# Attention's two projections as split products, and a ring of three buffers for x and attention's result

## The chip, the cores and the metric

The kernel runs on one core of one Trainium2 chip. The metric is the device time of one execution in microseconds (us); for the kernel before it is the median of three runs. TensorE is called PE below, VectorE DVE, ScalarE ACT, GpSimd POOL and SyncE, which issues most of the DMAs, SP.

## The reference

Two layers over 4096 tokens (2 sequences of 2048) of 512 numbers, all in fp32. The first is a causal self-attention of one head on the normalised x, a cross-attention to 128 context rows, and a small feed-forward layer; the second is a mixture of experts.

```python
xn = layernorm(x)
a  = softmax(causal(xn Wq (xn Wk)^T / sqrt(512))) (xn Wv) + xn
h  = gamma * norm(a) + beta
c  = softmax(h Wcq (ctx Wck)^T / sqrt(512)) (ctx Wcv) + h
h  = gamma * norm(c) + beta
x1 = x + relu(gamma * norm(relu(h W1 + b1) + h) + beta)
xn = layernorm(x1)
out = x1 + shared_expert(xn) + sum of 4 of 32 routed experts(xn)   # 640 places an expert
```

Each expert is `(silu(xn w1) * (xn w3)) w2`. Of the 8 groups of 4 experts, the 4 best are kept for a token, and of these the 4 best experts.

## The kernel before, in words

Four parts follow one another. **Preparation** (`prepare`) transposes weights and forms `M = Wq Wk^T`, so that the scores are `xn M xn^T`, and the context's products. **Attention and tokens** (`attend_and_tokens`) does all that stands ahead of the experts. The **shared expert** works off 8 groups of 512 tokens in steps h and z. Then the **routed experts** (`experts`) gather their tokens by a table of slots.

The order in attention is a list of steps (`attention_order`), which every engine walks through in the same order. There are 8 groups of 512 tokens, s = 0 to 7, 4 in each sequence, and 32 tiles a of 128 queries. For each group: `x` turns the normalised x by 16 transposes on PE into banks 0 to 3, and ACT copies them to `xnT` (L1045); four `q` steps make `QM = M^T xnT` (L909, 4 fp32 products of 128x512 each) and four `v` steps make `V = xnT Wv` (L916, 4 products each), and ACT copies each result out; then `s` (scores of a tile) and `p` (probabilities times V) follow tile by tile. The last p step of an earlier tile, where it has several, is put off until between x and q. DVE takes the scores' maximum, and adds the residual: `A = O / sum + XN` (L1148).

`XNorm` loads a group of x into one of two buffers `XN` (SP, L329), takes statistics (DVE, L334), and normalises in place (L350). SP loads group g+2 after the last p of group g (L774 to L778). `A` is a ring of three other buffers; the token steps work in it.

The **token steps** carry each half group (h = 0, 1) through the layers that follow: 31 steps of one half in series (`HALF_STEPS`), and 8 for the whole group (`GROUP_STEPS`: choice of experts, `rank`, `place`, `slots`), then 128 scatters in all from POOL's queue into the slot table. A half of group g begins when the same half of group g-1 is through. `token_places` puts them between the steps above by a planner (`Clock`) with a cost for each step and engine; all engines follow the list that results. PE uses banks 6 and 7 for halves 0 and 1. `rank` counts into bank 7 (L1015), so that the first transpose of half 1 of the next group waits until DVE's `place` has read it (L968).

A product of split operands is three products of fp32r parts (`matmul`, L55 to L61): with `hi` the rounded operand (an ACT copy into an fp32r tile) and `lo` the rest (a DVE subtraction),

```python
    pe.matmul(out, lhsT[0], rhs[0], start=start, stop=False)
    pe.matmul(out, lhsT[0], rhs[1], start=False, stop=False)
    return pe.matmul(out, lhsT[1], rhs[0], start=False, stop=stop)
```

The shared and the routed experts use it already. In the profile a plain fp32 product is listed as two matmuls, and each fp32r product as one.

Of the kernel before, what the change touches and what calls it, by code (L numbers as in the profile page):

```python
# [63 lines left out]
def kernel_program(nc, x, ctx_1024, Wq, Wk, Wv, Wcq, Wck, Wcv, gamma, beta, W1, b1,  # L64
# [7 lines left out]
    with ExitStack() as keep:  # L72
# [52 lines left out]
        norm_x = XNorm(nc, keep, k["XN"], x)  # L125
# [6 lines left out]
def prepare(nc, k, norm_x, ctx_in, Wq, Wk, Wv, Wcq, Wck, Wcv, wg):  # L132

    ident, causal, M, Gc, Vc, wgT = (k[n] for n in ("ident", "causal", "M", "G", "Vc", "wgT"))
    with ExitStack() as ctx:
# [17 lines left out]
        filled, copied = sem("prep_filled"), sem("prep_copied")  # L153
# [3 lines left out]
        def _(sp):  # L157
# [6 lines left out]
            sp.dma_start(k["Wv"][:], Wv.rearrange("(c p) n -> p c n", p=P)).then_inc(loaded["Wv"], 16)  # L164
# [73 lines left out]

        @block.vector
        def _(dve):  # L240
            dve.wait_ge(const_ready, 4)
            dve.tensor_copy(k["iota"][:], iota_i[:])
            copies = [(WqT, 512), (WkT, 512), (WcqT, 512), (cxT[:], B * KC), (M[:], 512),
                      (KcT[:], B * KC), (Gc[:], B * KC)]
            for step, (dst, n) in enumerate(copies):
                dve.wait_ge(filled, step + 1)
                lo = 4 * (step % 2)
                dve.tensor_copy(dst, ps[:, lo:lo + 4, 0:n]).then_inc(copied, 1)
                if step == 5:
                    norm_x.stats(dve, 0)  # L250
# [67 lines left out]
class XNorm:  # L318


    def __init__(self, nc, stack, XN, x):
# [4 lines left out]
        self.loaded = [stack.enter_context(nc.semaphore(f"x_loaded{i}")) for i in range(2)]  # L326

    def load(self, sp, g):
        sp.dma_start(self.XN[g % 2][:], self.x_v[g]).then_inc(self.loaded[g % 2], 16)  # L329

    def stats(self, dve, g):
        dve.wait_ge(self.loaded[g % 2], 16 * (g // 2 + 1))
        for t in range(GT):
            last = dve.bn_stats(self.m["stats"][:, t, :], self.XN[g % 2][:, t, :])  # L334
# [12 lines left out]
    def norm(self, dve, g):  # L347
        dve.wait_ge(self.s["rstd_ready"], g + 1)
        for t in range(GT):
            last = dve.tensor_scalar(self.XN[g % 2][:, t, :], self.XN[g % 2][:, t, :], self.m["mv"][:, t, 0:1],  # L350
# [193 lines left out]
class Clock:  # L544
# [12 lines left out]
    def pe_time(kind, a, j=0):  # L557
# [3 lines left out]
        return {"x": 1.75, "q": 3.43, "v": 3.43, "h": 5.5, "z": 5.5}[kind]  # L561

    @staticmethod
    def dve_time(kind, a, j=0):
# [3 lines left out]
        return {"s": 0.5 + keys * 0.00104, "p": 0.9, "h": 3.0, "z": 1.4}.get(kind, 0.0)  # L568

    @staticmethod  # L570
    def act_time(kind, a, j=0):
# [3 lines left out]
        return {"x": 2.4, "q": 0.7, "v": 0.7, "p": 0.7, "h": 3.0, "z": 0.0}[kind]  # L575
# [42 lines left out]
def token_places(order):  # L618
# [13 lines left out]
    done = {}  # L632
    chains = {(g, h): [HALF_STEPS if h < 2 else GROUP_STEPS, 0, 0.0, 0] for g in range(B * G) for h in range(3)}

    def ready(g, h):
# [12 lines left out]
        if name == "turn1a" and g and h == 1:  # L648
            needs.append(("place", g - 1, 2))
# [10 lines left out]
    while chains:  # L660
# [4 lines left out]
        crosses = i == 0 or steps[i - 1][1] != who or steps[i - 1][3]  # L665
        p, end = clock.take(who, place, at + HOP * bool(crosses), cost, behind)
# [10 lines left out]
    return places  # L677


def attend_and_tokens(nc, k, ahead, norm_x, shared, shared_weights, x, W1, gamma, beta, b1, x1_dram, xn_dram, xnT_dram,  # L680
# [9 lines left out]
    places = token_places(order)  # L690
    plan = [(order[p] if p < len(order) else None, places[p]) for p in range(len(places))]

    place_of = {token: p for p, (_, tokens) in enumerate(plan) for token in tokens}
    for g in range(1, B * G):
        assert all(place_of["turn3b", g, h] < order.index(("h", g - 1, 0)) for h in range(2))
        assert place_of[f"scatter{SCATTER_STEPS - 1}", g - 1, 2] <= place_of["hot", g, 2]
        assert g < 3 or all(place_of["xn", g - 3, h] < order.index(("p", g * GT, 0)) for h in range(2))
# [6 lines left out]
    x_norm_at = {("s", (s - 1) * GT + 3, groups_of[(s - 1) * GT + 3] - 1): s for s in range(1, B * G)}  # L704

# [5 lines left out]
    with ExitStack() as ctx:  # L711
# [6 lines left out]
        XN, xnT, V, QM, probs, probsT = (k[n] for n in ("XN", "xnT", "V", "QM", "probs", "probsT"))  # L718
# [923 lines left out]
```

## Time and profile before

| what | value |
|---|---|
| median of 3 runs | 2528.41 us (2528.27 to 2529.99) |
| the profiled execution's own time | 2527.52 us |
| its span, first to last instruction | 2525.8 us |
| mean granted clock of PE | 0.994 |
| instructions | 31869 |
| HBM over the span | 123 GB/s |

The span is what the views of the trace cover; the rest of the execution's time, 1.7 us, lies around it. A row of a timeline gives the start, the time to the end of its last instruction, and the idle time of the engine before it with what ended that. Matmuls overlap: from the start of one to the start of the next is less than what one is listed with, so steps are measured from start to start.

### The profile page before, as it was taken

The numbers are of one execution on the slowest core, as the hardware profiler recorded it, in microseconds if no ns is written. First come the engines' busy times: TensorE is split into PE (matmuls) and PEld (weight loads), VectorE is DVE, ScalarE is ACT, GpSimd is POOL, SyncE is SP. The second block draws the span as 40 slices with busy tenths as digits, with TensorE's granted clock in tenths as the row PEclk, the third lists the DMA queues.
The fourth block names the chain that finished last, engine by engine and source line by source line (L and its number), as shares of the span: only waits on it lengthen the run. The fifth ranks groups of instructions, "written<-read, shape, count | busy, mean of one in ns | idle before, by whom it ended". The sixth has DMA issues, their size and how long they took to land. (4 is left out here: it accounts for less than half of the span.)

```text
span 2525.8 us, 31869 instructions
## 1 busy us (share of the span) xinstructions
PE 2471.7 (98%) x11384; PEld 1849.5 (73%) x11384; DVE 1284.8 (51%) x2363; ACT 718.6 (28%) x1145; POOL 814.5 (32%) x830
## 2 busy tenths in 40 slices
PE   7999999999999999999999999999999999999997
PEld 5455555455555555687888889899999899999987
DVE  2245655456646554644534544554555555545554
ACT  0212121122122222221223333343334333334332
POOL 1211122113131312030133444364534545345343
PEclk9999999999999999999999999999999999999999
DMA  4101111011111111132255555465555556555453
GB/s 164 49 25 50 51 34 51 17 51 37 56 34 57 35 44 63 63 125 95 89 176 167 178 177 177 151 217 158 183 168 161 193 164 195 158 161 193 147 177 111
DMA packets 141616, 290.58 MB, mean 115 GB/s; under 512 B 25574, under 2 KB 33766, under 8 KB 140512
## 3 DMA queue, kind: packets, MB, share of 16 engines
q1 hardware_dynamic: 97216, 181.91, 21.9%
q0 software_dynamic: 44320, 107.64, 13.4%
q8 instruction: 46, 0.75, 0.1%
q14 instruction: 34, 0.28, 0.0%
HBM read 233.54 MB, written 77.10 MB: 123 GB/s over the span
## 5 line engine op out<-in xcount | busy, mean ns | idle before, releaser
L59 PE MATMUL ps_exp<-xeT_hi,ew_hi 128*128 x1472 | 495.2, 336 | 0.0
L61 PE MATMUL ps_exp<-xeT_hi,ew_lo 128*128 x1472 | 485.0, 329 | 0.0
L60 PE MATMUL ps_exp<-xeT_lo,ew_hi 128*128 x1472 | 484.4, 329 | 0.0
L1464 POOL DMA_INDIRECT out<-yo,slots x160 | 220.2, 1376 | 275.2 <-DVE yo L1615 239.9
L61 PEld LDWEIGHTS ps_exp<-xeT_hi,ew_lo 128*128 128x128 f32 x1472 | 276.3, 188 | 10.2
L60 PEld LDWEIGHTS ps_exp<-xeT_lo,ew_hi 128*128 128x128 f32 x1472 | 276.8, 188 | 9.1
L59 PEld LDWEIGHTS ps_exp<-xeT_hi,ew_hi 128*128 128x128 f32 x1472 | 276.6, 188 | 8.9
L265 POOL TENSOR_SCALAR veps<-mv 128x2 f32<-128x2 f32 x64 | 30.4, 474 | 765.0 <-DVE mv L278 765.0
L1598 DVE TENSOR_TENSOR gate_e<-ps_exp,sil_e 128x320 f32<-128x320 f32 (+3 forms) x184 | 99.3, 540 | 324.8 <-ACT sil_e L1564 324.8
L952 PE MATMUL ps_att<-V,probsT 128*128 128x512 f32 x544 | 247.0, 594 | 2.5 <-ACT probsT L1039 2.5
L312 POOL DMA_INDIRECT xe<-xn,slots x165 | 162.0, 982 | 268.5 <-PE ps_exp L1474 190.3
L933 PE MATMUL ps_att<-xnT,QM 128*128 128x512 f32 (+3 forms) x640 | 244.7, 529 | 0.0
L307 DVE TENSOR_TENSOR ew_lo<-w_raw,ew_hi 128x2048 fp32r<-128x2048 f32 x98 | 223.9, 2285 | 39.8 <-ACT ew_hi L303 39.8
L1455 POOL DMA_INDIRECT yo<-out,slots x160 | 173.7, 1086 | 136.0 <-DMA out<-yo,slots 96.2
L59 PE MATMUL ps_exp<-ew_hi,ge_hi 128*128 128x512 f32 x536 | 208.8, 390 | 2.9 <-issue 2.9
L61 PE MATMUL ps_exp<-ew_hi,ge_lo 128*128 128x512 f32 x536 | 209.1, 390 | 0.0
L60 PE MATMUL ps_exp<-ew_lo,ge_hi 128*128 128x512 f32 x536 | 208.9, 390 | 0.0
L1564 ACT ACTIVATE sil_e<-ps_exp 128x320 f32<-128x320 f32 (+3 forms) x184 | 87.9, 478 | 391.6 <-PE ps_exp L61 290.7
L933 PEld LDWEIGHTS ps_att<-xnT,QM 128*128 128x128 f32 x640 | 113.8, 190 | 102.3 <-issue 94.7
L303 ACT CAST ew_hi<-w_raw 128x2048 fp32r<-128x2048 f32 x98 | 183.8, 1908 | 0.0
L875 POOL DMA_INDIRECT slot_table<-pair,slot x128 | 133.3, 1042 | 129.6 <-DVE slot L1333 92.6
L952 PEld LDWEIGHTS ps_att<-V,probsT 128*128 128x128 f32 x544 | 97.6, 190 | 99.6 <-issue 97.2
(192 smaller groups left out, 3698.0 us busy)
## 6 DMA issues: line engine op xcount, KB each, us to landing
w_raw<-in_L_ffn_w SPq DMA_DIRECT2D x98, 1024.0 KB, 5.2
XN<-in_x SPq DMA_DIRECT2D x8, 1024.0 KB, 5.2
T<-in_x SPq DMA_DIRECT2D x16, 512.0 KB, 3.6
x<-A SPq DMA_DIRECT2D x16, 512.0 KB, 2.8
xn<-H SPq DMA_DIRECT2D x16, 512.0 KB, 2.8
xn2T<-T SPq DMA_DIRECT2D x16, 512.0 KB, 3.2
xT<-xn2T SPq DMA_DIRECT2D x8, 1024.0 KB, 10.5
x1t<-x SPq DMA_DIRECT2D x8, 1024.0 KB, 6.3
```

What stands on the lines that cost most here:

```text
L59: pe.matmul(out, lhsT[0], rhs[0], start=start, stop=False)
L60: pe.matmul(out, lhsT[0], rhs[1], start=False, stop=False)
L61: return pe.matmul(out, lhsT[1], rhs[0], start=False, stop=stop)
L303: act.copy(self.W[m][0][:], self.raw[m][:]).then_inc(self.raw_hi[m], 1)
L307: dve.tensor_tensor(self.W[m][1][:], self.raw[m][:], self.W[m][0][:].bitcast(F32), ALU.subtract).then_inc(self.raw_split[m], 1)
L312: pool.indirect_dma_start(out=self.xe[min(e, 1)][:, t, :], out_offset=None, in_=self.xn_dram, in_offset=bass.IndirectOffsetOnAxis(ap=self. ...
L875: pool.indirect_dma_start(out=table, out_offset=bass.IndirectOffsetOnAxis(ap=slot[:, t, j:j + 1], axis=0), in_=pair[:, t, j, :], in_offset ...
L933: mm = pe.matmul(ps[:, bank, 0:w], QM[:, c, a % GT * P:(a % GT + 1) * P], xnT[:, c, 512 * j:512 * j + w], start=(c == 0), stop=(c == C - 1))
L952: mm = pe.matmul(ps[:, O, :], probsT[:, i % 2, (t % 4) * P:(t % 4 + 1) * P], V[:, t, :], start=(t == 0), stop=(t == a % QT))
L1455: pool.indirect_dma_start(out=yo[:, t, :], out_offset=None, in_=out, in_offset=bass.IndirectOffsetOnAxis(ap=slots[:, e, t, 0:1], axis=0), ...
L1464: pool.indirect_dma_start(out=out, out_offset=bass.IndirectOffsetOnAxis(ap=slots[:, e, t, 0:1], axis=0), in_=yo[:, t, :], in_offset=None, ...
L1598: dve.tensor_tensor(gate[:, n % 2, 0:w], ps[:, 2 * (n % 3) + 1, 0:w], sil[:, n % 2, 0:w], ALU.mult).then_inc(s["gated"], by)
```

## The change

It does six things. (1) q and v become three products of split operands: `M`, `Wv` and the turned x (`xs`) have a hi and a lo part. M is split in preparation, from its PSUM banks; Wv once, in step x of group 0; x in every step x, from PSUM: ACT rounds two banks at a time, DVE subtracts, and ACT makes `xnT` after that (the scores still use it in fp32). (2) `xs` lies over `probs[0]` and beside `probsT`. (3) XN's buffers go: x is loaded into the ring `A` of three, and attention's result is written over its own residual there. (4) So group g+3 is loaded when both halves of xn of group g are stored, and x1 too; the third group at the start; the shared expert's first weights, whose raw buffer lies over `xs`, after the last v. (5) `rank` counts into the bank of whichever half the planner finds idle, and the next transpose in that bank waits for `place`. (6) The planner's costs of x, q and v follow.

```diff
-        k["M"] = at("M_qk", 40, [P, C, D])
-        k["Wv"] = at("Wv_sb", 48, [P, C, D])
+        k["M"] = tuple(at(f"M_{part}", kb, [P, C, D], F32R) for part, kb in (("hi", 40), ("lo", 64)))
+        k["Wv"] = tuple(at(f"Wv_{part}", kb, [P, C, D], F32R) for part, kb in (("hi", 48), ("lo", 72)))
+        k["Wv_raw"] = at("Wv_raw", 32, [P, C, D])
-        k["XN"] = [at(f"XN{i}", 64 + 8 * i, [P, GT, D]) for i in range(2)]
+        k["xs"] = tuple(at(f"xs_{part}", kb, [P, C, GN], F32R) for part, kb in (("hi", 80), ("lo", 100)))
...
-        norm_x = XNorm(nc, keep, k["XN"], x)
+        norm_x = XNorm(nc, keep, k["A"], x)
...
+        @block.scalar
+        def _(act):
+            act.wait_ge(filled, 5)
+            act.copy(M_hi[:], ps[:, 0:4, :]).then_inc(M_hi_made, 1)
...
+                if step == 4:
+                    dve.wait_ge(M_hi_made, 1)
+                    dve.tensor_tensor(M_lo[:], ps[:, lo:lo + 4, :], M_hi[:].bitcast(F32), ALU.subtract).then_inc(copied, 1)
...
-        return {"x": 1.75, "q": 3.43, "v": 3.43, "h": 5.5, "z": 5.5}[kind]
+        return {"x": 1.75, "q": 2.75, "v": 2.75, "h": 5.5, "z": 5.5}[kind]
...
-        return {"s": 0.5 + keys * 0.00104, "p": 0.9, "h": 3.0, "z": 1.4}.get(kind, 0.0)
+        return {"s": 0.5 + keys * 0.00104, "p": 0.9, "x": 2.6, "h": 3.0, "z": 1.4}.get(kind, 0.0)
...
-        return {"x": 2.4, "q": 0.7, "v": 0.7, "p": 0.7, "h": 3.0, "z": 0.0}[kind]
+        return {"x": 5.2, "q": 0.7, "v": 0.7, "p": 0.7, "h": 3.0, "z": 0.0}[kind]
...
-        if name == "turn1a" and g and h == 1:
-            needs.append(("place", g - 1, 2))
+        if (name, g, h) in turn_behind:
+            needs.append(("place", turn_behind[name, g, h], 2))
+        if name == "rank":
+            needs.append(free_bank(at)[1])
...
+        assert g < 3 or all(place_of["xn", g - 3, h] < order.index(next(p for p in x_stats_at if x_stats_at[p] == g))
+                            for h in range(2))
...
+            norm_x.load(sp, 2)
+            xn_halves = [0] * (B * G)
             for step, tokens in plan:
-                if step and step[0] == "p" and step[1] % GT == GT - 1 and step[2] == groups_of[step[1]] - 1:
-                    g = step[1] // GT + 2
-                    if g < B * G:
-                        sp.wait_ge(s["a_ready"], step[1] + 1)
-                        norm_x.load(sp, g)
-                if step == ("x", 1):
+                if step == ("v", B * G - 1, GT - 1):
+                    sp.wait_ge(s["v_made"], B * G * GT)
                     shared.load_weight(sp, 0, shared_weights[0])
...
                         sp.dma_start(xn_v[g][:, tiles, :], H[:, tiles, :]).then_inc(s["xn_stored"][h], 16)
+                        xn_halves[g] += 1
+                        if xn_halves[g] == 2 and g + 3 < B * G:
+                            both(sp, "x1_stored", 16 * (g + 1))
+                            norm_x.load(sp, g + 3)
...
@@ -901,20 +942,25 @@
                     for c in range(C):
                         for t in range(GT):
                             mm = pe.transpose(ps[:, c, t * P:(t + 1) * P],
-                                              XN[a % 2][:, t, c * P:(c + 1) * P], ident[:])
-                    mm.then_inc(s["xn_turned"], 1)
+                                              A[a % 3][:, t, c * P:(c + 1) * P], ident[:])
+                        if c % 2:
+                            mm.then_inc(s["xn_turned"], 1)
                 elif kind == "q":
-                    pe.wait_ge(s["xnT_copied"], 2 * a + 2)
+                    if j == 0:
+                        pe.wait_ge(s["xs_split"], 2 * a + 2)
+                    if j % 2 == 0:
+                        pe.wait_ge(s["xnT_copied"], 2 * a + j // 2 + 1)
                     for e in range(C):
-                        mm = pe.matmul(ps[:, j, :], M[:, e, j * P:(j + 1) * P],
-                                       xnT[:, e, a % G * GN:(a % G + 1) * GN], start=(e == 0), stop=(e == C - 1))
+                        mm = matmul(pe, ps[:, j, :], tuple(w[:, e, j * P:(j + 1) * P] for w in M),
+                                    tuple(x[:, e, :] for x in xs), e == 0, e == C - 1)
                 elif kind == "v":
                     pe.wait_ge(s["q_copied"], a * C + j + 1)
+                    if a == 0:
+                        pe.wait_ge(s["Wv_split"], 1)
                     for e in range(C):
-                        mm = pe.matmul(ps[:, j, :], xnT[:, e, at:at + P], Wv[:, e, :],
-                                       start=(e == 0), stop=(e == C - 1))
+                        mm = matmul(pe, ps[:, j, :], tuple(x[:, e, j * P:(j + 1) * P] for x in xs),
+                                    tuple(w[:, e, :] for w in Wv), e == 0, e == C - 1)
...
@@ -1040,10 +1091,15 @@
             def attend(kind, a, j=0):
                 if kind == "x":
-                    act.wait_ge(s["xn_turned"], a + 1)
                     for h in range(2):
+                        act.wait_ge(s["xn_turned"], 2 * a + h + 1)
+                        act.copy(xs[0][:, 2 * h:2 * h + 2, :], ps[:, 2 * h:2 * h + 2, :]).then_inc(s["xs_hi"], 1)
+                    for h in range(2):
+                        act.wait_ge(s["xs_split"], 2 * a + h + 1)
                         act.copy(xnT[:, 2 * h:2 * h + 2, a % G * GN:(a % G + 1) * GN], ps[:, 2 * h:2 * h + 2, :]
                                  ).then_inc(s["xnT_copied"], 1)
...
@@ -1128,6 +1183,16 @@
             def attend(kind, a, j=0):
+                if kind == "x":
+                    for h in range(2):
+                        dve.wait_ge(s["xs_hi"], 2 * a + h + 1)
+                        dve.tensor_tensor(xs[1][:, 2 * h:2 * h + 2, :], ps[:, 2 * h:2 * h + 2, :],
+                                          xs[0][:, 2 * h:2 * h + 2, :].bitcast(F32), ALU.subtract
+                                          ).then_inc(s["xs_split"], 1)
...
@@ -1142,11 +1207,9 @@
                     dve.wait_ge(s["pv_used"], first_group[a] + groups_of[a])
...
-                    if g >= 3 and a % GT == 0:
-                        both(dve, "x1_stored", 16 * (g - 2))
-                    dve.scalar_tensor_tensor(out=A[g % 3][:, a % GT], in0=ps[:, O, :], scalar=rinv[:, a:a + 1],
-                                             in1=XN[g % 2][:, a % GT], op0=ALU.mult, op1=ALU.add
+                    at = A[a // GT % 3][:, a % GT]
+                    dve.scalar_tensor_tensor(out=at, in0=ps[:, O, :], scalar=rinv[:, a:a + 1], in1=at,
+                                             op0=ALU.mult, op1=ALU.add
...
@@ -1011,8 +1057,13 @@
                     pe.wait_ge(s["hot_made"], g + 1)
+                    half, read, of = ranks_in[g]
+                    if read == "lmax":
+                        pe.wait_ge(s["lexped"][half], of + 1)
+                    else:
+                        pe.wait_ge(s["c_copied" if read == "c1" else "f_copied"][half], 2 * of + 2)
-                        mm = pe.matmul(ps[:, TK + 1, i * GT * E:(i + 1) * GT * E], m[ones][:],
+                        mm = pe.matmul(ps[:, TK + half, i * GT * E:(i + 1) * GT * E], m[ones][:],
```

The hunk at 901 is PE's code of the steps x, q and v, that at 1040 ACT's of x, those at 1128 and 1142 DVE's of x and p, and that at 1011 PE's of `rank`.

## Rows read from the trace of the kernel before

**Rows 1.** The page's first part: busy us (share of the span), instructions.

```profile
PE 2471.7 (98%) x11384; PEld 1849.5 (73%) x11384; DVE 1284.8 (51%) x2363; ACT 718.6 (28%) x1145; POOL 814.5 (32%) x830
```

**Rows 2.** By stage: us, busy us of PE, PEld, DVE, ACT, POOL, granted clock, DMA.

```profile
57.00:1038.00 981.00, 960.54 (x3250) 507.26 (x3250) 511.81 (x1302) 210.01 (x446) 211.12 (x288) 0.99 0.13 46
1038.00:1326.00 288.00, 287.37 (x1279) 232.60 (x1278) 138.99 (x277) 73.11 (x103) 55.12 (x54) 1.00 0.34 112
1326.00:2525.00 1199.00, 1179.41 (x6685) 1079.73 (x6684) 615.12 (x763) 435.47 (x596) 545.69 (x476) 1.00 0.54 170
```

**Rows 3.** Who PE waited for: us in total, times, longest us.

```profile
PE ps_att L892 <- ACT probsT L1039: 8.0, 7, 1.9
```

**Rows 4.** PE's timeline around one q step: start us, us, instruction.

```profile
844.56 3.60 PE L909 MATMUL ps_att<-xnT,M_qk 128*128 128x512 f32 x8
848.00 0.60 PE L971 MATMUL ps_att<-ident,H 128*128 128x128 f32 x4
```

**Rows 5.** PE's timeline in the shared expert: 24 products from the first row to the last.

```profile
1293.38 0.39 PE L59 MATMUL ps_att<-x_hi_s,sw_hi_s 128*128 128x512 f32 x1
...
1298.82 0.39 PE L59 MATMUL ps_att<-x_hi_s,sw_hi_s 128*128 128x512 f32 x1
```

**Rows 6.** ACT's and PE's timeline behind x(1).

```profile
110.48 1.93 ACT L1045 COPY xnT<-ps_att 128x1024 f32<-128x1024 f32 x2 [3.52 <-PE ps_att L903]
...
112.46 8.83 PE L909 MATMUL ps_att<-xnT,M_qk 128*128 128x512 f32 x16 [2.02 <-ACT xnT L1045]
```

**Rows 7.** PE's timeline from x to q, at s = 2 and at s = 7.

```profile
200.49 1.91 PE L903 MATMUL ps_att<-ident,XN 128*128 128x128 f32 x16
202.24 2.74 PE L952 MATMUL ps_att<-V,probsT 128*128 128x512 f32 x6
...
205.25 3.17 PE L909 MATMUL ps_att<-xnT,M_qk 128*128 128x512 f32 x7
...
838.11 2.74 PE L952 MATMUL ps_att<-V,probsT 128*128 128x512 f32 x6
840.69 0.59 PE L909 MATMUL ps_att<-xnT,M_qk 128*128 128x512 f32 x1
```

**Rows 8.** Groups by line and form: instruction xcount | busy us, mean ns | idle before.

```profile
L1556 ACT CAST xeT_hi<-ps_exp 128x640 f32 x128 | 88.3, 690 | 222.1 <-PE ps_exp L1474 222.1
...
L1173 DVE SCALAR_TENSOR_TENSOR H<-A,mv,gam 128x512 f32<-128x512 f32 x64 | 45.1, 747 | 0.8
...
L531 DVE TENSOR_TENSOR yt<-ps_att,x1t 128x1024 f32<-128x1024 f32 x16 | 19.5, 1222 | 22.5 <-PE ps_att L61 22.5
...
L1045 ACT COPY xnT<-ps_att 128x1024 f32<-128x1024 f32 x16 | 15.4, 1015 | 15.8 <-PE ps_att L903 15.8
```

**Rows 9.** DVE's timeline in the preparation.

```profile
37.81 1.23 DVE L248 COPY KcT<-ps_prep 128x1024 f32<-128x1024 f32 x1 [4.62 <-PE ps_prep L219]
```

**Rows 10.** SP's and DVE's timeline, group 4's xn and group 7's x; the page's issues.

```profile
760.14 0.36 SPq L822 DMA_DIRECT2D xn<-H  x1
...
803.55 2.46 DVE L334 BATCH_NORM_STATS2 x_stats<-XN 128x6 f32<-128x512 f32 x4
...
XN<-in_x SPq DMA_DIRECT2D x8, 1024.0 KB, 5.2
```

**Rows 11.** Busy time and granted clock of a short stretch behind x(1), columns as in rows 2.

```profile
113.40:116.90 3.50, 3.50 (x6) 1.40 (x5) 0.00 (x0) 0.00 (x0) 0.00 (x0) 0.52 0.02 5
```

**Rows 12.** POOL's, SP's and PE's timeline at the turn to the routed experts.

```profile
1272.75 0.96 POOL L875 DMA_INDIRECT slot_table<-pair,slot  x1 [0.30 <-issue]
...
1295.99 0.37 SPq L294 DMA_DIRECT2D slots<-slot_table  x1
...
1307.64 1.00 POOL L312 DMA_INDIRECT xe<-xn,slots  x1 [33.92 <-DMA slots<-slot_table]
1308.94 0.96 POOL L312 DMA_INDIRECT xe<-xn,slots  x1 [0.30 <-issue]
...
1328.53 4.04 PE L1474 MATMUL ps_exp<-ident,xe 128*128 128x128 f32 x20 [2.35 <-PEq L711]
```

More of the change, by code:

```diff
@@ L242, in _ @@
             dve.tensor_copy(k["iota"][:], iota_i[:])
[L243 removed]
+            copies = [(WqT, 512), (WkT, 512), (WcqT, 512), (cxT[:], B * KC), (M_lo[:], 512),
                       (KcT[:], B * KC), (Gc[:], B * KC)]
@@ L325, in __init__ @@
         self.s = {n: stack.enter_context(nc.semaphore(n + "_x")) for n in ("made", "var", "eps", "rstd_ready", "xn_ready")}
-        self.loaded = [stack.enter_context(nc.semaphore(f"x_loaded{i}")) for i in range(2)]
+        self.loaded = [stack.enter_context(nc.semaphore(f"x_loaded{i}")) for i in range(3)]
     def load(self, sp, g):
-        sp.dma_start(self.XN[g % 2][:], self.x_v[g]).then_inc(self.loaded[g % 2], 16)
+        sp.dma_start(self.XN[g % 3][:], self.x_v[g]).then_inc(self.loaded[g % 3], 16)
     def stats(self, dve, g):
-        dve.wait_ge(self.loaded[g % 2], 16 * (g // 2 + 1))
+        dve.wait_ge(self.loaded[g % 3], 16 * (g // 3 + 1))
         for t in range(GT):
-            last = dve.bn_stats(self.m["stats"][:, t, :], self.XN[g % 2][:, t, :])
+            last = dve.bn_stats(self.m["stats"][:, t, :], self.XN[g % 3][:, t, :])
         last.then_inc(self.s["made"], 1)
@@ L629, in put, with free_bank @@
         places[p].append(token)
-    done = {}
+    done, ranks_in, turn_behind = {}, {}, {}
     chains = {(g, h): [HALF_STEPS if h < 2 else GROUP_STEPS, 0, 0.0, 0] for g in range(B * G) for h in range(3)}
+    def free_bank(at):
+        found = []
+        for h in range(2):
+            g, i = min(((g, chains[g, h][1]) for g in range(B * G) if (g, h) in chains), default=(B * G, 0))
+            names = [step[0] for step in HALF_STEPS]
+            if i <= names.index("turn1a"):
+                read, turn = ("lmax", g - 1, h), ("turn1a", g, h)
+            elif names.index("c1") < i <= names.index("turn2a"):
+                read, turn = ("c1", g, h), ("turn2a", g, h)
+            elif names.index("g1") < i <= names.index("turn3a"):
+                read, turn = ("g1", g, h), ("turn3a", g, h)
+            else:
+                continue
+            if turn not in turn_behind and read in done:
+                found.append((max(at, done[read][1]), read, turn, h))
+        return (found and min(found)[3], *min(found)[1:3]) if found else (None, ("none", 0, 0), None)
     def ready(g, h):
@@ L665, in token_places @@
         crosses = i == 0 or steps[i - 1][1] != who or steps[i - 1][3]
+        if name == "rank":
+            ranks_in[g], (read, of, _), turn = free_bank(at)
+            ranks_in[g] = ranks_in[g], read, of
+            if turn[1] < B * G:
+                turn_behind[turn] = g
         p, end = clock.take(who, place, at + HOP * bool(crosses), cost, behind)
@@ L689, in attend_and_tokens @@
     order = attention_order() + shared_order(0, B * G)
-    places = token_places(order)
+    places, ranks_in, turn_behind = token_places(order)
     plan = [(order[p] if p < len(order) else None, places[p]) for p in range(len(places))]
[L693 to L697, printed above, removed]
     groups_of = [a % QT // GT + 1 for a in range(B * QT)]
@@ L704, in attend_and_tokens @@
     x_norm_at = {("s", (s - 1) * GT + 3, groups_of[(s - 1) * GT + 3] - 1): s for s in range(1, B * G)}
+    place_of = {token: p for p, (_, tokens) in enumerate(plan) for token in tokens}
+    for g in range(1, B * G):
+        assert all(place_of["turn3b", g, h] < order.index(("h", g - 1, 0)) for h in range(2))
+        assert place_of[f"scatter{SCATTER_STEPS - 1}", g - 1, 2] <= place_of["hot", g, 2]
+        assert g < 3 or all(place_of["xn", g - 3, h] < order.index(next(p for p in x_stats_at if x_stats_at[p] == g))
+                            for h in range(2))
     last_tile = B * QT - 1
@@ L716, in sem @@
             return ctx.enter_context(nc.semaphore(name))
-        XN, xnT, V, QM, probs, probsT = (k[n] for n in ("XN", "xnT", "V", "QM", "probs", "probsT"))
+        xnT, xs, V, QM, probs, probsT = (k[n] for n in ("xnT", "xs", "V", "QM", "probs", "probsT"))
         A, H, T = k["A"], k["H"], k["T"]
@@ L1130, in attend @@
             def attend(kind, a, j=0):
+                if kind == "x":
+                    for h in range(2):
+                        dve.wait_ge(s["xs_hi"], 2 * a + h + 1)
+                        dve.tensor_tensor(xs[1][:, 2 * h:2 * h + 2, :], ps[:, 2 * h:2 * h + 2, :],
+                                          xs[0][:, 2 * h:2 * h + 2, :].bitcast(F32), ALU.subtract
+                                          ).then_inc(s["xs_split"], 1)
+                    if a == 0:
+                        dve.wait_ge(s["Wv_hi"], 1)
+                        dve.tensor_tensor(Wv[1][:], k["Wv_raw"][:], Wv[0][:].bitcast(F32), ALU.subtract
+                                          ).then_inc(s["Wv_split"], 1)
                 if kind == "s" and j == groups_of[a] - 1:
```

26 lines of the change are left out of this document (13 added, 13 removed).

## The prediction

> **What bounds the kernel now.** I read the page's busy times first: TensorE (PE) is occupied for 98% of the span [rows 1]. That share is inflated, since overlapping matmuls are counted with modelled ends, so the second view cuts the span into stages. From 57 to 1038 us attention and the token steps run (the stage that the change touches), then the shared expert to 1326, then the 32 routed experts. PE is busy for 960.5 of 981 us, 287.4 of 288 and 1179.4 of 1199, at a granted clock of 0.99 to 1.00, while in the first stage VectorE (DVE) has 512 us of work and ScalarE (ACT) 210 [rows 2]. The third view lists PE's own waits: the largest group, for ACT's copy of transposed probabilities, is 8.0 us in all [rows 3]. So PE's instruction stream is the bound in every stage: what is taken out of it shortens the run, and work added to ACT or DVE costs only where PE then stands.
>
> **The change part by part.**
>
> *The products.* Steps q and v are 8 groups x 8 = 64. Today one is four fp32 products of 128x512, recorded as eight matmuls; from the start of such a step to the next instruction on PE are 848.00 - 844.56 = 3.44 us [rows 4]. The new form is twelve products of rounded operands (fp32r), in the triples that the shared expert already uses. There 24 products of the same shape take 1298.82 - 1293.38 = 5.44 us, 0.227 each [rows 5]; twelve make 2.72. The saving is 0.72 us a step, 64 x 0.72 = 46.1 us, all of it on PE. The weight loads that go with the matmuls rise from eight to twelve a step, but rows 5 contain them. The Trainium skill (TensorE: Matmul & The Clock Gate, "Wait — 56ns, not 53.3ns?") gives the spacing of warm back-to-back matmuls as columns over 2.4 GHz and some 2.5 ns more, 0.216 us for 512 columns. The trace disagrees, at 0.227 with a weight load before each; by the page, as an estimate, the saving would be 54 us and the sum 8 lower, which has no chance of its own, since rows 5 hold these very shapes.
>
> *The split of x.* Today, in x(1) (s = 1), PE ends its 16 transposes, ACT copies 2 x 1024 columns in 1.93 us, and PE stands 2.02 us until q can start [rows 6]. The new q waits for both low halves. Count from the end E of the transposes; sixteen take 202.24 - 200.49 = 1.75 us [rows 7], so the first eight end 0.87 earlier. ACT's cast of 1024 columns is not in the trace; the bounds are 0.69 (640 columns) and 1.015 (a plain copy of 1024) [rows 8]; I take the latter, the same length. DVE's subtraction from PSUM over 1024 columns is priced by the same form at 1.22 [rows 8]. High halves end at E+0.15 and E+1.1, low halves at E+1.4 and E+2.6; q starts at E+2.65, that is 0.6 later than now. ACT's copy of xnT comes behind and hides beside the first two q steps; q(2) needs its second half at E+3.7, but starts only at E+2.65+5.4.
>
> Behind these waits are queued, on ACT, the copies of QM and the token transposes' copies to T, and on DVE the residual sum that PE's next p step needs, and token steps. Each is held up some 3 us eight times; PE has other steps in between.
>
> Three x steps have nothing between x and q: s = 0, 1, 5. They lose 0.6 each: +1.8. (At s = 0 the slow transposes give the first half more lead; nothing hangs on it.) The other five have a postponed p step there. The shortest covers are 840.69 - 838.11 = 2.6 us at s = 7 and 205.25 - 202.24 = 3.0 at s = 2 [rows 7], against a need of 2.65 if DVE is free. A token's norm already on DVE is two instructions of 0.75 us [rows 8] in front. Bounds: nothing, and 5 x 1.5 = 7.5 if each meets one uncovered; I take +1.5, since the two short covers lie at the need and the other three are longer.
>
> *The other waits of PE.* ACT gets 8 x 2.0 us more and DVE 8 x 2.4 us more, in a stage that is 46 us shorter. Waits like those of rows 3 can vanish or double: -8 to +8. I take +3, above the middle, as the load per time grows.
>
> *Preparation.* ACT rounds M (2048 columns, twice 1.015) and DVE then subtracts instead of copying: 2.0 us more in a chain. DVE sits idle 4.6 us ahead of its next copy [rows 9], which hides them; without that cover they would cost 2 once. Wv's split (2.0 on ACT, then twice 1.22 on DVE) runs beside the first four q steps, 10.9 us long: 0.
>
> *The ring.* The load of x for group g+3 moves on SP's queue from behind the last p of g+1 to behind both xn stores of g, with a wait for the x1 stores, which are issued before the last layer norm begins and are taken as done by then. What it holds up on that queue is the store of xn2T and the reload of x. The tightest case by today's times: xn stored at 760.14, statistics on DVE at 803.55, a margin of 43.4 us, against 5.2 us for the load [rows 10]. DVE's wait for the load is queued ahead of the score maxima, so a late load would stop PE; with this margin it costs 0. The third group's load now goes out at the start and the shared expert's first weights after the last v, both far ahead of use: 0.
>
> *The ranks.* The count goes to whichever token bank is idle; a transpose that had to wait for DVE's placing no longer does, another may. No PE wait for it is in the trace; bounds -2 and +2, taken as 0.
>
> **Sum** against the profiled execution's own time, 2527.5 us: -46.1 + 1.8 + 1.5 + 3 = -39.8, so 2487.7; the median of the runs shown lies 0.9 above that execution: **2488.5 us**. With the low ends of the unknown terms (-46.1 + 1.8 + 0 - 8 - 2) it would be 2474, with the high ends (1.8 + 7.5 + 8 + 2 + 2) 2504. They will not all fall together, and I call 2480 to 2496 this case.
>
> **The rivals.**
>
> *A: new gaps at x, each followed by the low clock.* After the idle 2.02 us in x(1) two q's are listed with 8.83 us where 2 x 3.44 + 0.16 are due (the tail of the last one, 3.60 - 3.44 [rows 4]), 1.8 more [rows 6], and in 113.4 to 116.9 the granted clock is 0.52, the 1.2 GHz level, with PE at work [rows 11]. So a gap of 2 us costs 3.8. [...] If token steps ahead on DVE uncover all five covered x steps by 2 us, that is 5 x 3.8 = 19 in place of my 1.5: 2506. Against it: the plan of steps is told of x's new DVE time and puts tokens around it. For it: at s = 7 and 2 the cover is no longer than the need.
>
> *B: the token chain becomes the bound.* A half's 31 steps follow each other in series, group after group. If they do not speed up with PE, the last scatter stays at 1272.75 us, and 2 us later the slot table's load (11.65 us from issue to the first gather) and five gathers 1.3 us apart follow it [rows 12], the last of which lands, as an estimate, 10 us after the first starts; the routed experts start near 1275 + 11.6 + 10 = 1297 instead of 1328.5 - 40 = 1288.5: +8, so 2497, and more if PE also stands among the tokens. Against it: today the gap from the last scatter to that load is 23 us.
>
> *C: better than the sum.* Relieved by shorter steps and the free choice of bank, the 8 us of waits of rows 3 go and x's covers hold: -46.1 + 1.8 - 8, or 2476. For it speaks that the stalls are many and short; against it, that DVE's and ACT's work grows.
>
> *D: slower, by the ring.* The place is DVE's wait for x, five groups (3 to 7). If the xn tokens slip by more than 43.4 - 5.2 = 38 us, each microsecond beyond stops PE in each of the five. It decides from 40 / 5 = 8 us beyond, a slip of 46; at 50 it would be 5 x 12 - 40 = +20: 2548. Against it: this margin is the tightest of today's, and the tokens' PE steps come sooner with the rest. For it: the tokens are late by a whole group already, and half a group waits for the one before it.
>
> *E: the split does not pay here*: the new products keep fp32's 0.43 us for each pass. Twelve would then make 5.16 against 3.44, +110 us. Rows 5 show the same shapes at 0.227.
>
> **How the numbers follow.** Forecast 0.64, A 0.14, B 0.12, C 0.06, D 0.03, E 0.01. The point is the forecast's. The range reaches from 2480 to 2506, so that it takes in B and A; C, D, E and the forecast's tails stay out. A measurement of this kernel tells about 0.2% (5 us) from no change. Forecast, A, B, C are faster by more than that (0.96, of which I keep 0.01 for a mixture that comes out level); D and E are slower.
>
> **What would show it.** Right: q and v steps 2.7 us apart; PE idle near 2.65 us before the first q at s = 1 and 5 and little at the others; the first stage's end near 998 instead of 1038; stages two and three as long as now. Wrong: gaps with a granted clock near 0.5 at five or more x steps (A), PE waiting for transposed experts' tokens at the start of the third stage (B), DVE waiting for x's load ahead of its statistics (D).

## The result and the profile after

| | us, median of the runs | runs |
|---|---|---|
| before | 2529.16 (2528.27 to 2529.99) | 4 |
| after | 2497.63 (2494.13 to 2498.25) | 4 |

The ratio is 0.987, 95% interval 0.9857 to 0.9882: faster by 31.5 us. The forecast was 2488.5, with a range of 2480 to 2506: the direction and the range held, the point was 9 us too low. The profiled execution of after took 2498.25 us, its span 2496.1; all times below count from the start of that span.

The stages of after first, columns as in [rows 2]:

```profile
57.00:1003.00 946.00, 915.67 (x3470) 554.01 (x3470) 522.61 (x1285) 224.94 (x456) 198.37 (x284) 0.99 0.14 46
1003.00:1296.00 293.00, 292.84 (x1314) 236.76 (x1314) 148.44 (x313) 77.71 (x112) 57.14 (x59) 1.00 0.35 114
1296.00:2495.00 1199.00, 1179.44 (x6686) 1079.49 (x6684) 615.18 (x763) 435.19 (x596) 542.86 (x476) 1.00 0.52 171
```

The third stage is as long as before, 1197.5 us from PE's first expert tile to the span's end against 1197.3, with 1179.4 us of PE busy in both [rows 2], so everything happened ahead of it. The first stage is 35 us shorter, the second 5 us longer: it has 1314 matmuls in place of 1279, tokens that used to run beside attention. So the two must be taken together. The start of PE's first instruction of attention to that of its last one of the shared expert: before 57.1 to 1325.8, 1268.7 us; after 57.9 to 1295.9, 1238.0 us. That is 30.7 less. Counting PE's instructions, 512 fp32 matmuls at 0.429 us (219.6) became 768 products at 0.227 (174.3), which is 45.3 less. Hence PE now stands or runs slowly for 14.6 us more in these two stages; the forecast had allowed 6.3 (1.8 + 1.5 + 3). This subtraction, made on the one profiled execution, is used below for every variant.

Where it stands is in the list of PE's waits, of after from 57 to 1296 us: for whom, us in total, times, longest us. The list sums to 33.2 us, that of before up to 1326 us to 24.4; the other 6 us of the 14.6 are slower work.

```profile
PE ps_att L59 <- DVE xs_lo L1189: 10.0, 4, 2.7
PE ps_att L933 <- ACT probsT L1090: 6.9, 7, 1.5
...
PE ps_att L1017 <- DVE H L1243: 3.6, 1, 3.6
PE ps_att L1017 <- ACT T L1130: 3.5, 3, 1.2
```

The wait at x in the same list of before, at three x steps:

```profile
PE ps_att L909 <- ACT xnT L1045: 6.0, 3, 2.0
```

The wait of [rows 3] is still there with 6.9 us. The first line is the split of x, 10.0 us at four x steps (0, 1, 5 and 6) in place of 6.0 at three. The last two are waits of a token's transpose (L1017, `turn*`): a new single one of 3.6 us, and three for ACT's copy. The 10.0 us at x, by the timeline behind x(1), ACT's, DVE's and PE's:

```profile
105.05 1.93 ACT L1096 CAST xs_hi<-ps_att 128x1024 fp32r<-128x1024 f32 x2 [2.65 <-PE ps_att L944]
...
106.09 2.36 DVE L1189 TENSOR_TENSOR xs_lo<-ps_att,xs_hi 128x1024 fp32r<-128x1024 f32 x2 [0.37 <-ACT xs_hi L1096]
107.35 2.15 ACT L1099 COPY xnT<-ps_att 128x1024 f32<-128x1024 f32 x2 [0.38 <-DVE xs_lo L1189]
...
108.51 0.79 PE L59 MATMUL ps_att<-xs_hi,M_hi 128*128 128x512 f32 x1 [2.62 <-DVE xs_lo L1189]
```

PE waits 2.62 us against 2.02 [rows 6], exactly the 0.6 more of the forecast; cast and subtraction last what it took for them (1.0 and 1.2 each). The wait that nobody had counted is the 3.6 us, in the timeline of step p(30,0), that is p of tile 30, its first block of keys:

```profile
956.71 2.29 DVE L452 TENSOR_TENSOR sw_lo_s<-sw_raw,sw_hi_s 128x2048 fp32r<-128x2048 f32 x1 [3.67 <-ACT sw_hi_s L448]
...
958.92 2.29 DVE L469 TENSOR_TENSOR x_lo_s<-xT,x_hi_s 128x2048 fp32r<-128x2048 f32 x1
...
961.12 1.41 DVE L1243 SCALAR_TENSOR_TENSOR H<-H,rstd,bet 128x512 f32<-128x512 f32 x2
962.58 0.72 PEld L1017 LDWEIGHTS ps_att<-ident,H 128*128 128x128 f32 x4 [4.43 <-DVE H L1243]
962.58 1.12 PE L1017 MATMUL ps_att<-ident,H 128*128 128x128 f32 x4 [3.60 <-DVE H L1243]
...
963.49 3.46 PE L1053 MATMUL ps_att<-wgT,T 128*128 128x32 f32 x16
```

Read it upwards: PE waits for norm2b(6,1), a token step of the second half of group 6 (L1243); that stands on DVE behind two splits for the shared expert, 2.29 us each, which the kernel puts ahead of the tokens of this step and the planner does not price. Ahead of the first split DVE also stands idle for 3.67 us, until ACT has rounded the shared expert's weight (L448). And the 16 matmuls that follow take 3.46 us, where the same 16 take 1.87 at full clock (a run below): the stall of 3.6 costs some 8. Granted clock (the third value from the end) of after behind it:

```profile
962.00:968.00 6.00, 5.42 (x24) 5.20 (x25) 1.50 (x5) 1.13 (x6) 0.00 (x0) 0.50 0.59 201
```

The ring, in the timeline of SP and DVE, answering to [rows 10]:

```profile
749.68 0.36 SPq L859 DMA_DIRECT2D xn<-H  x1
750.14 0.41 SPq L340 DMA_DIRECT2D A<-in_x  x1
...
759.51 2.46 DVE L345 BATCH_NORM_STATS2 x_stats<-A 128x6 f32<-128x512 f32 x4
```

The margin of 43.4 us, from the store of xn to the statistics, has become 9.8; from the load's own issue it is 9.4, against 6.0 for the load (the page's median). DVE didn't wait, but 3.4 us more and it would have. And the turn to the experts, in the timeline of POOL, SP and PE, answering to [rows 12]:

```profile
1263.90 0.96 POOL L916 DMA_INDIRECT slot_table<-pair,slot  x1 [0.30 <-issue]
...
1266.11 1.57 SPq L305 DMA_DIRECT2D slots<-slot_table  x1
...
1298.66 1.62 PE L1537 MATMUL ps_exp<-ident,xe 128*128 128x128 f32 x9 [2.35 <-PEq L750]
```

The last scatter is only 8.9 us earlier, while PE reaches the experts 29.9 us earlier; of the 23 us between the scatter and the slots' load, 2 are left.

### The profile page after: what moved, and what is told of

The parts are those of the page before. It is cut to its first block and busy times, and to the rows that moved or that the text cites. A ratio compares the mean times of both kernels' runs of the same rounds, so it can differ in the third digit from the quotient of the medians.

```text
span 2496.1 us, 32443 instructions
## 1 busy us (share of the span) xinstructions
PE 2432.6 (97%) x11640; PEld 1900.7 (76%) x11640; DVE 1304.5 (52%) x2380; ACT 741.0 (30%) x1165; POOL 800.9 (32%) x830
## 5 line engine op out<-in xcount | busy, mean ns | idle before, releaser
L59 PE MATMUL ps_exp<-xeT_hi,ew_hi 128*128 x1472 | 495.1, 336 | 0.0
L59 PEld LDWEIGHTS ps_exp<-xeT_hi,ew_hi 128*128 128x128 f32 x1472 | 276.6, 188 | 8.9
L276 POOL TENSOR_SCALAR veps<-mv 128x2 f32<-128x2 f32 x64 | 24.0, 375 | 763.3 <-DVE mv L289 763.3
L318 DVE TENSOR_TENSOR ew_lo<-w_raw,ew_hi 128x2048 fp32r<-128x2048 f32 x98 | 223.9, 2285 | 39.8 <-ACT ew_hi L314 39.8
L59 PE MATMUL ps_exp<-ew_hi,ge_hi 128*128 128x512 f32 x536 | 208.8, 390 | 3.2 <-issue 3.2
```

The costliest lines, as they stand in the source:

```text
L318: dve.tensor_tensor(self.W[m][1][:], self.raw[m][:], self.W[m][0][:].bitcast(F32), ALU.subtract).then_inc(self.raw_split[m], 1)
```

## The experiments

All are edits of after; each was timed beside the kernel before, whose median was 2528.1 to 2529.6 us in the three sets. The last column is PE's added standing and slow time in the first two stages, by the subtraction above, in the profiled execution; that of e3_old_plan took 2487.1 us and that of e1_splits_behind 2492.8, the fastest and the slowest of their five.

| run | median us (runs) | ratio, 95% interval | more PE standing than before |
|---|---|---|---|
| after | 2497.6 (4) | 0.9857 to 0.9882 | 14.6 |
| e2_fp32 | 2549.0 (5) | 1.0064 to 1.0092 | 20.1 (no products saved) |
| e1_splits_behind | 2490.0 (5) | 0.9833 to 0.9859 | 9.4 |
| e3_old_plan | 2489.2 (5) | 0.9829 to 0.9856 | 5.2 |
| e10_old_prices | 2497.7 (4) | 0.9857 to 0.9887 | 13.3 |
| e4_copies_behind | 2495.8 (4) | 0.9854 to 0.9884 | 12.9 |
| e5_exps_behind | 2494.9 (4) | 0.9848 to 0.9878 | 12.4 |
| e6_filler | 2499.9 (4) | 0.9866 to 0.9896 | not counted (filler) |
| e7_load_slices | 2496.5 (4) | 0.9854 to 0.9884 | 12.9 |
| e7_load_32 | 2508.9 (5) | 0.9903 to 0.9930 | 24.7 |
| e9_plan_told | 2506.4 (4) | 0.9896 to 0.9926 | 0.8 |
| e11_low_first | 2489.5 (5) | 0.9829 to 0.9856 | 5.4 |
| e12_low_first_filler | 2488.8 (5) | 0.9822 to 0.9849 | not counted (filler) |

**Are the products worth what the forecast said?** e2_fp32:

```
-  matmul(pe, ps[:, j, :], (M_hi, M_lo)[e], (xs_hi, xs_lo)[e])      # three products
+  pe.matmul(ps[:, j, :], M[0][:, e, ...].bitcast(F32), xnT[:, e, ...])    # shortened; v likewise, with xnT and Wv[0]
+  ahead of j == 0: wait for both copies of xnT instead of the first
```

> The products of x with M and Wv are made in fp32 again (4 fp32 products for 12 fp32r ones in each of the 64 steps), from the rounded weights and the unsplit x; the low parts are still made and waited for but left out of the sum. All else is the changed kernel. Theory (the products alone gave the 46 us that the forecast put to them, and the new waits took back some 15): 2497.6 + 46 = 2543.6 us, 2541 to 2546, so slower than the kernel before by some 14. Rival (the products were worth less on the path, about the 32 us that were gained): 2529 to 2533 us.

It took 51.4 us more than after, above the expected range. The edit itself lengthens a wait: q(0) now waits for the second copy of xnT too, and from PE's last instruction before it to the first product PE loses 3.92 us in place of 2.79 at x(1), 4.01 for 2.88 at x(5), 3.60 for 2.48 at x(6). In PE's waits of e2 from 57 to 1346 us one line differs from after's, that of x:

```profile
PE ps_att L953 <- ACT xnT L1098: 15.6, 5, 3.8
```

That is 5.6 us more than 10.0, and a fifth place, x(2). The low clock adds 1.5 us behind x(6) that after does not have, and takes 1.1 us less at p(30,0). So 45 to 46 of the 51.4 us are left for the products. (The last column of the table can't say this, since it is formed with the 45.3.) The big term of the sum is right, and what is missing was taken back by waits and by slower work behind them.

**The stall at p(30,0).** e1_splits_behind, on DVE:

```
-  if step == shared_split_at[1]: shared.weight_lo(dve, 1); shared.x_lo(dve, 0)
   for name, g, h in tokens: token(name, g, h)
+  if step == shared_split_at[1]: shared.weight_lo(dve, 1); shared.x_lo(dve, 0)
```

> VectorE takes the two splits of the shared expert (2.29 us each) behind the tokens of step p(30,0) instead of ahead of them; the plan is left alone. Theory (the stall of 3.6 us at 958 to 962 us and the 4.4 us of low clock after it come from these splits, which the plan does not price, standing ahead of norm2b(6,1)): both go, 2497.6 - 8.0 = 2489.6 us, 2488 to 2491. Rival (the token chain is late for other reasons, and the wait turns up at the next token or at the first shared product): 2496 to 2498 us.

2490.0, as the theory had it; each of its five runs is below each of after's. PE's timeline of this run at the same place:

```profile
958.01 3.60 PE L998 MATMUL ps_att<-V,probsT 128*128 128x512 f32 x8
961.45 0.60 PE L1017 MATMUL ps_att<-ident,H 128*128 128x128 f32 x4
961.89 1.87 PE L1053 MATMUL ps_att<-wgT,T 128*128 128x32 f32 x16
```

No wait, and 1.87 us for the 16 small matmuls. The stall came from the order of work on DVE: the two splits, and the wait for ACT ahead of the first, no longer hold the token up.

**Where does that order come from?** It isn't in the old plan. e3_old_plan puts both of the planner's inputs back, e10_old_prices only the prices:

```
   pe_time: -  "q": 2.75, "v": 2.75    +  "q": 3.43, "v": 3.43        # both runs
   dve_time: - "x": 2.6                act_time: - "x": 5.2  + "x": 2.4
   free_bank -> bank 7 behind lmax of half 1; turn1a(g+1, 1) behind place(g)   # e3 alone
```

> The changed kernel with the order of before: the planner prices q, v and x as it did, and the ranks are counted in bank 7 behind lmax of half 1, so that every token stands at its old place between the steps. The split products and the ring stay. Theory of the forecast (new order and free bank are worth next to nothing; what is lost is lost at x): 2497.6 less the 8 us of the stall at p(30,0), which the old order does not have, 2489 to 2492 us. Rival (the old places were sized for slower steps; with steps 0.7 us shorter the token chain lags behind its places and TensorE waits at them): 2500 to 2515 us.

> The changed kernel with its free banks for the ranks, but the planner prices q, v and x as before the change (3.43 us for a product step, nothing for VectorE and 2.4 us for ScalarE at x). With the run of the old order at 2489.2 us this parts the two things that had changed the order. Theory A (the new prices cost the 8 us: they bring tokens into the steps x and p(30,0)): 2487 to 2491 us. Theory B (the ranks' free bank costs them, since it makes the order whatever the prices): 2495 to 2499 us. The shared expert's first product, at 1003 us in the changed kernel, comes at 994 to 997 us by A and at 1002 us or later by B.

The old order gives 2489.2, next to the forecast's number (2488.5); PE's instructions come in the same order as before the change. With the free bank put back in and the old prices kept, the 8 us are back: 2497.7, theory B (the first shared product comes at 1006.2). So the choice of bank loses them without the new prices. They are not lost at one unlucky place: the 3.6 us at p(30,0) are not in e10, whose stalls stand elsewhere, so that this stall of after needs the new prices as well. That both orders lose the same 8 us is not explained. PE's waits of e3_old_plan from 57 to 1290 us:

```profile
PE ps_att L59 <- DVE xs_lo L1187: 10.0, 4, 4.8
PE ps_att L931 <- ACT probsT L1088: 8.0, 7, 1.9
...
PE ps_att L996 <- ACT probsT L1088: 2.5, 5, 0.7
```

and of e10_old_prices from 57 to 1294 us:

```profile
PE ps_att L933 <- ACT probsT L1090: 10.5, 8, 3.3
PE ps_att L59 <- DVE xs_lo L1189: 9.8, 3, 4.8
...
PE ps_att L1023 <- ACT T L1130: 2.9, 2, 1.7
PE ps_att L933 <- DVE A L1211: 2.7, 1, 2.7
```

The 3.3 us in the first line are on DVE, in its timeline ahead of them:

```profile
771.66 2.46 DVE L345 BATCH_NORM_STATS2 x_stats<-A 128x6 f32<-128x512 f32 x4
...
775.36 0.69 DVE L1379 TENSOR_REDUCE r_pos<-zero 128x16 f32<-128x512 f32 x1
776.08 0.42 DVE L1252 TENSOR_REDUCE cmax<-ps_att 128x2 f32<-128x256 f32 x1
```

x's statistics, the ranks' `reach` and cmax(5,1) now fall together; ACT's exponentials wait for cmax, the copy of probabilities stands behind them, and PE waits for that. With the bank chosen freely, half 1 no longer waits for `place`, tokens of both halves and the ranks come closer together, and DVE is late at more places. It buys little: the last scatter is at 1229.2 us in e10, at 1233.2 in e3. Why the same tokens packed closer cost PE more in each case was read from these places, not shown for every stall. What the new prices alone cost (with the old bank) is not shown; by the planner's list they would put the last turned tiles behind the shared expert's step that reads them.

**ACT's queue at x.** e4_copies_behind and e5_exps_behind:

```
e4:  step x:  cast xs_hi, cast xs_hi, [+ copies of turned tiles T], copy xnT, copy xnT, [- T]
e5:  ahead of x(6):  - exp(cmax(4,1))     behind x(6)'s two casts:  + exp(cmax(4,1))
```

> On ScalarE the two copies of x transposed (1.01 us each) stand behind the copy of a token's turned tile in the steps x(3) and x(7), instead of ahead of it. Theory (the two gaps of 1.14 and 1.21 us there, which end at that copy, are the two copies' queueing): 2497.6 - 2.3 = 2495.3 us, 2494.5 to 2496. Rival (the first product then waits for the copies of x instead): 2497 to 2499 us.

> On ScalarE the two exponentials of the compressed scores of (4,1), planned at the step ahead of x(6), stand behind x(6)'s two copies of the high part, which in the changed kernel waited behind them for VectorE's cmax. Theory (the gap of 2.31 us ahead of the first product of x(6) is this queueing): 1.7 to 2.3 us less, 2495.5 us. Rival (the low part is late anyway, since VectorE is busy with place, norm3b and cmax until 670.9 us): 0.5 us or less, 2497 to 2498 us.

Medians 1.9 and 2.7 us below after; intervals overlap, so the trace has to speak. In e4 the line "L1017 <- ACT T" falls from 3.5 us, 3 times, to 1.2, once; in e5 "L59 <- DVE xs_lo" falls from 10.0 to 8.1. Both theories hold at their places; in the totals they are not clear of noise. These waits are the "+1.5" of the forecast, in fact 1.14 + 1.21 (x(3), x(7)) and 2.31 (x(6)).

**The low clock behind x.** e6_filler:

```
+  if j == 0 and a in (1, 5):
+      for n in range(9): pe.matmul(ps[:, PT, :], M[0][:, n % C, 0:P], M[1][:, n % C, :], start=True, stop=True)
```

> Ahead of the first product of x(1) and of x(5) TensorE makes nine products of constants into a bank that is free then (9 x 0.227 = 2.0 us), inside the gap of 2.7 to 2.8 us in which it waits for the low part of x. Theory (the gap itself costs what it lasts, and 1.5 to 1.9 us more at each place because the granted clock falls behind it; with the engine busy the clock stays up): 2497.6 - 3.3 = 2494.3 us, 2493.5 to 2495.5. Rival 1 (the clock falls there anyway): 2497.5 us. Rival 2 (the filler ends after the low part is ready and delays the products): 2498 us or more.

The total is inconclusive: four runs from 2496.0 to 2507.1. In the stages before the experts the profile shows a part of the expected 3.3 us: PE's time from attention's first instruction to the last shared product is 1236.2 us, 1.8 less than in after. Granted clock of this run behind x(1) and at x(6):

```profile
107.00:111.00 4.00, 3.43 (x16) 2.52 (x15) 3.74 (x5) 1.94 (x2) 0.00 (x0) 1.00 0.00 0
...
669.00:675.00 6.00, 3.69 (x10) 2.65 (x10) 5.62 (x11) 3.19 (x4) 0.00 (x0) 0.77 0.00 0
```

and of after:

```profile
107.00:111.00 4.00, 2.49 (x6) 2.01 (x7) 3.96 (x6) 2.03 (x2) 0.00 (x0) 0.62 0.02 4
...
672.00:678.00 6.00, 3.69 (x15) 2.35 (x14) 5.21 (x10) 3.60 (x4) 0.00 (x0) 1.00 0.00 0
```

The fall behind x(1) is gone, but x(6), whose gap of 2.31 us is as long as in after, now has one. That the filler removed the first is not shown: e9_plan_told (below) has no filler and the same waits of 2.62 and 2.72 us at x(1) and x(5), and there the clock does not fall either:

```profile
107.00:111.00 4.00, 2.93 (x13) 2.44 (x14) 3.75 (x5) 1.95 (x2) 0.00 (x0) 1.00 0.00 0
575.50:581.00 5.50, 5.07 (x24) 4.24 (x25) 4.71 (x9) 2.38 (x4) 2.98 (x4) 1.00 0.00 0
```

The rest of the profiled run's loss lies among the experts, where PE stands at 1336 and 1380 us for nothing that the profile shows (its waits from 1300 to 1400 us):

```profile
PE ps_exp L61 <- issue: 3.4, 2, 2.0
PE ps_exp L59 <- issue: 3.4, 2, 1.9
```

What causes these is open.

**Is the ring near its limit?** e7_load_slices, then e7_load_32 (32 in place of 8):

```
-  sp.dma_start(self.XN[g % 3][:], self.x_v[g])
+  for n in range(8): sp.dma_start(self.XN[g % 3][:, :, cols(n)], self.x_v[g][:, :, cols(n)])    # g >= 3
```

> The load of x into a used buffer of the ring is made in 8 transfers of 64 columns each instead of one, to make it slower by about 10 us; nothing else is changed. In the changed kernel x(7) is asked for 9.4 us ahead of its statistics and lands 3.4 us ahead of them, the others 23 us and more. Theory (the ring is next to being a bound): VectorE waits at the statistics of x(7) alone, for the load's time less 9.4 us, and TensorE for a part of it: with a load of 16 us 2500 to 2505 us. Rival (the ring has room): 2497.6 us, 2496.5 to 2498.5.

> As the run with 8 slices, which took 8.0 us from the first issue to the last landing and so stayed within 9.4 us, but with 32 transfers of 16 columns: at 0.57 us an issue some 21 us. Theory (the ring is next to being a bound): VectorE waits some 12 us at the statistics of x(7) alone, TensorE waits for the tokens and the row maxima behind them, 2503 to 2511 us. Rival (VectorE's wait is taken up by its idle time): 2496 to 2500 us.

The first missed its purpose: at x(7) the eight transfers took 7.4 us from the first issue to the last landing (748.6 to 756.0 us), still inside 9.4, and nothing moved. The second gave 2508.9, 11.3 above after. DVE's and PE's waits of e7_load_32 from 740 to 790 us:

```profile
DVE x_stats L348 <- DMA A<-in_x: 11.3, 1, 11.3
```

```profile
PE ps_att L1001 <- ACT probsT L1093: 7.1, 1, 7.1
```

At x(7) alone, as the margins had said. PE first uses up what it has in hand, stands 7.1 us, then loses a further 2.7 by slower work.

**Is the token chain near its limit?** e9_plan_told:

```
+  splits = {("s", 29, 0): 2.3, ("p", 30, 0): 4.6}     # added to dve_time; 1.9 and 4.5 to act_time
```

> The planner is told of the shared expert's early splits (VectorE 2.3 us at s(29,0), 4.6 us at p(30,0), ScalarE 1.9 and 4.5 us); it then puts the last groups' tokens later, the last slots from the fifth to the sixth of the shared expert's eight passes and the last scatter behind its last product. Theory (the stall of 8 us at p(30,0) goes, but the token chain becomes the bound: the experts start some 17 us after the last scatter, which moves from 1264 us to about 1295 us): 2497.6 - 8 + 10 to 14 = 2500 to 2504 us. Rival (the chain still has room, and only the stall goes): 2489 to 2491 us.

2506.4, slower than after by 8.8 and above the expected range, though PE stands least of all in the first two stages (0.8, also because the clock falls neither behind x(1) nor behind x(5)): the last shared product is at 1281.8, 14.1 us earlier. Then, in the timeline of POOL, SP and PE:

```profile
1280.80 0.95 POOL L920 DMA_INDIRECT slot_table<-pair,slot  x1 [0.30 <-issue]
...
1282.92 0.36 SPq L305 DMA_DIRECT2D slots<-slot_table  x1
...
1303.73 2.58 PE L1541 MATMUL ps_exp<-ident,xe 128*128 128x128 f32 x11 [21.58 <-PEq L754]
```

From the last scatter to the first transposed expert tile it takes 22.9 us, and PE idles 21.6. In after the same chain would be through at 1263.9 + 22.9 = 1286.8, 11.9 us before PE needs it. But after's own load of the slots, issued behind two transfers of 1 MB, takes 10.0 us to land where e9's takes 4.3. POOL's timeline of after, its first gather for the first expert and its first one for the second:

```profile
1276.42 0.99 POOL L323 DMA_INDIRECT xe<-xn,slots  x1 [11.56 <-DMA slots<-slot_table]
...
1285.70 0.94 POOL L323 DMA_INDIRECT xe<-xn,slots  x1 [3.27 <-PE ps_att L61]
```

Between the two sets of five POOL idles 3.27 us for PE: by so much the first could come later and hold up nothing. So rival B did not happen there, with 3.3 to 11.9 us in hand, but it is the next bound.

**A better version.** e11_low_first is e3 with one token moved, e12_low_first_filler has the filler of e6 besides:

```
e11, on DVE:  step p(18,0): - norm1b(4,0)     behind x(5)'s two subtractions: + norm1b(4,0)
```

> The old order again, with one token moved on VectorE: norm1b(4,0), planned at the step ahead of x(5), goes behind the two subtractions of x(5)'s low part, which waited 2.3 us for it. Theory (the gap of 4.95 us ahead of the first product of x(5) is 2.9 us of the split's own chain and 2.1 us of this queueing): 2489.2 - 2.1 = 2487 us, 2486 to 2488. Rival (norm1b is waited for in its turn, by TensorE at turn1a(4,0)): 2489 us.

> The same with the nine filler products ahead of the first product of x(1) and x(5). In the run of the filler alone the profile showed no gap and no low clock at the two places, 2.8 us less up to the shared expert's first product, and a new stretch of low clock of 1.8 us at x(6); its total was spread too widely to tell. Theory: 2487 - 2.5 = 2484.5 us, 2483 to 2486. Rival (the low clock turns up elsewhere, as at x(6)): 2487 us.

At x(5) PE loses 3.63 us in place of 4.95, not 2.9, since the residual sum and norm1a still stand ahead; the total does not move (2489.5), against the theory. In the two profiled executions e11 loses 1.4 us behind x(1), where its granted clock falls (0.66 from 107 to 112 us) and e3's does not. With the filler it is 2488.8, again above the theory's range, and the last shared product is at 1282.5 instead of 1286.7, but in the profiled run the experts took 3 us longer. e1, e3, e11 and e12 lie within 1.2 us and can't be told apart; each beats after by some 8 us, e3 by the least: the split products and the ring, with the old prices and the old bank.

## Why the prediction was right, and where it was not

- **The products**, -46.1: right. 45.3 by the instructions, 45 to 46 by e2.
- **The split of x where nothing covers it**, +0.6 each: right, 2.36, 2.62 and 2.72 at x(0), x(1) and x(5) against 2.02, 1.6 us in place of 1.8.
- **The split where a p step covers it**, +1.5: too small. The forecast named what is queued behind the split on ACT and added that PE has other steps in between; at x(3) and x(7) the next thing for PE is exactly the turned tile (1.14 and 1.21 us), and at x(6) the casts themselves stand behind exponentials (2.31). That is 4.7 where 1.5 stood; e4 and e5 show both causes. But these places, too, are the new order's: in e3 none of the three shows, and x(5) waits 4.79 us, 2.2 above the forecast's 2.6, behind norm1b.
- **The ranks**, "bounds -2 and +2, taken as 0": the step that failed. The bounds priced the wait that goes and the wait that comes, not that the planner makes a new order of all tokens from the new rule and the new prices. That order costs 2497.6 - 2489.2 = 8.4 us, and e10 shows that the new bank loses as much without the new prices. It is a balance over many places; the largest by far in after is p(30,0), 8 us, on work that the planner does not price (e1).
- **Other waits**, +3: not found. In e3, with everything but the order, the waits for ACT's probabilities (8.0 and 2.5) are those of before, and all waits away from x's split are only 0.3 longer. The forecast's 39.8 us and the 38.9 that e3 gains by the medians of its set (2528.1 - 2489.2) agree in part by luck: this 3 was too much, x(5) took 2.2 more than was priced, and some 1 us of the 5.2 in the table is slower work and no wait.
- **The ring**, 0: right in cost, but "with this margin" was not. The margin fell by 34 us (43.4 to 9.8), since x's statistics came 44.0 us sooner (803.55 to 759.51) and the xn store 10.5. A margin between two things that speed up differently can't be taken from before. e7_load_32 shows that D's mechanism is real.
- **Rivals.** A wanted all five covered x steps uncovered, each with the low clock behind it. By the split only x(6) was, for 2.31 us, and the clock did not fall there (1.00, above); it fell behind x(1) (0.62, above) and x(5) (0.80 from 576 to 581 us), where nothing was to cover the split. The Trainium skill (TensorE: Matmul & The Clock Gate, "Why this matters for your kernels") warns of idle gaps between bursts of matmuls; the 3.6 us at p(30,0) agree, with a granted clock of 0.50 behind them. B: 2497 was its number, by accident; its chain had room (3.3 to 11.9 us). C, E: no.

## What to carry to other kernels

When an edit changes a rule that a planner schedules by, the price of the edit is that of the whole new order; build the old order with the new work (as e3) and the new rule with the old prices (as e10) before calling the scheduling part free. Work that stands in a queue but not in the planner's prices (here two splits of 2.29 us) is where a new order hurts first. After speeding up the bound, list again the margins that were wide: here two of them shrank from 43 to 10 and from 23 to 2 us.

## What was not expected of the hardware

The same gap is not always followed by the low clock. Behind x(1) PE waits 2.62 us for the same producer in after and in e3_old_plan, with the same instructions on PE before it; in after the clock from 107 to 111 us is 0.62 (shown above), in e3_old_plan it is 1.00:

```profile
107.00:111.00 4.00, 2.83 (x13) 2.37 (x14) 3.85 (x5) 2.03 (x2) 0.00 (x0) 1.00 0.02 4
```

In e9 it is 1.00 as well. At x(5) PE waits 2.72 us in seven of the profiled runs; the 24 instructions behind it, the same in each, take 6.7 us in three of them (after, e4, e7_load_32), 8.0 in e1, and 5.1 to 5.2 in three (e5, e7_load_slices, e9). So a fall that is missing in one run need not be the work of its edit, and what such a gap costs beyond its own length, 0 to 2.8 us here, has to be read over several runs.
